# The second mixture in three shares, its placing and its first sums spread over the tile slots

## The chip, the cores and the metric

One Trainium2 chip, one core. The metric is the device time of one launch in microseconds (us). The kernel before took 1114.7 us in the median of three runs (1114.2 to 1117.26). The engines are PE (TensorE), DVE (VectorE), ACT (ScalarE), POOL (GpSimd) and SP (SyncE).

## The reference, cut to what matters

Input: x of 8 sequences x 512 tokens x 128 features, all float32. Four blocks follow one another, each in a frame of layer norms:

```
x = x + LN(memory_attention(LN(x)))
x = x + LN(mixture0(LN(x)))
x = x + LN(state_space(LN(x)))
x = x + LN(mixture1(LN(x)))
```

The change is in mixture1, the last block. With xn the layer norm with gamma and beta, it computes:

```
logits = clip(xn @ router_w.T); probs = clip(softmax(logits))
topk_p, topk_i = top_k(probs, 2)
for each of 8 experts e:
    xe = xn * gate[:, e]                    # 0 unless e is one of the token's two
    g, u = split(xe @ gate_up_w[e].T)       # 2 x 256
    out += (silu(g) * u) @ down_w[e].T      # 256 -> 128
return x + out
```

## The kernel before, in words

The 4096 tokens are 32 tiles of 128 rows; a batch is 4 tiles (512 tokens), so there are 8 batches. A mixture never multiplies a token by an expert that it did not choose. It works through these stages:

- Routing. For each batch the layer norm is finished (DVE, POOL, ACT), the rows are turned and multiplied by the router weights (PE), and the logits are copied out (`logits_out`, L968).
- Placing (`place1`, L1846 on, called from `route_slot_vector`). For one share, that is a run of whole batches, DVE finds the two chosen experts of each token, their weights (`gain`), and with two matmuls of PE that count rows (`rank`, L1152) the place of each token's two rows in a list sorted by expert. It is a chain of about forty short DVE instructions, each waiting for the one ahead (`vdo`). DVE then multiplies the rows by the first weight (`xe[0]`, L1865), ACT by the second (`xe[1]`, L1903).
- Scatter (`scatter_tiles`, L1275). POOL issues two indirect DMAs per tile of 128 tokens, which write its rows into the sorted list in device memory. `moe1_gpsimd` puts two tiles of the first share behind each of the last rounds of routing.
- Tile slots (`experts_tensor`, `experts_scalar`, `experts_vector`). The sorted list of a share has 2 x its tiles + 8 tiles of 128 rows, since each expert's run is rounded up. One slot handles one such tile, as a pipeline over PE, ACT and DVE: in slot s PE turns tile s (L1348), multiplies tile s-1 by gate and up (L1353), turns the hidden rows of tile s-2 (L1361) and multiplies tile s-3 by down (L1369). DVE makes the product (L1405) and copies the result out (L1413). SP loads four tiles at a time (L1432) and stores four (L1436). The first load of a share waits until all its scatters have landed, and stands behind a store of the share ahead.
- Gather (`gather_gpsimd`, L1290). POOL fetches the two results of each tile's tokens with two indirect DMAs, once all tiles of the share are stored. All gathers of mixture1 stand behind all its scatters in POOL's queue.
- Sums (`moe1_vector`, L1878). Per batch: residual + both results, statistics, the last layer norm, the last addition, the store to `out`.

Before, mixture1 has the shares 3 and 5 batches: 32 + 48 = 80 tile slots. The first share is placed in the middle of routing, the second at its end, before the first tile slot of DVE. The sums begin after the last slot. Each engine's program is written out in the order of the Python code; no scheduler moves anything, so an instruction that waits holds all that follow it on its engine.

Of the kernel before, what the change touches and what calls it, by code (L numbers as in the profile page):

```python
# [19 lines left out]
P = 128  # L20
# [29 lines left out]
SHARES = (Shares(4, 4), Shares(3, 5))  # L50
# [56 lines left out]
def build(nc, x_d, packed_d, up0_d, down0_d, up1_d, down1_d, out_d):  # L107
    ctx = ExitStack()
    with ctx:
# [862 lines left out]
        def front_vector(v, gated):  # L972
            branch, fresh = {}, {}
            v.sem_inc(sg("hs_ready"), 1)
            for s in range(EARLY + UP_LAG + 2):
# [16 lines left out]
                if h is not None:  # L992
                    v.wait_ge(sg("lg_out"), SHARES[0].b[h + 1])
                    place0_keys(v, h)
                    for step in PLACING:
                        step(v, 0, h)
            asked_of["memory"] = (branch, fresh)
            v.wait_ge(sg("pr_ready"), 1)
            for h in range(SHARES[0].n):
                weights(v, 0, h)  # L1000
# [109 lines left out]
        def route_slot_vector(v, s):  # L1110
# [4 lines left out]
            if s >= ROUTE_LAG:  # L1115
# [3 lines left out]
                if h is not None:  # L1119
                    v.wait_ge(sg("lg_out"), BATCH + b + 1)  # L1120
                    place1(v, h)

        def route_slot_scalar(act, s, asked, share, second_rows):
# [4 lines left out]
            if 1 <= s <= BATCH:  # L1128
# [5 lines left out]
                h = places_at(1, s - 1, ROUTE_LAG)  # L1134
                if h is not None:
                    second_rows(h)
# [3 lines left out]
            if s == BATCH + 1:  # L1140
                h = places_at(1, BATCH, ROUTE_LAG)
                if h is not None:
                    second_rows(h)
                share(SHARES[1].n - 1)
                second_rows(SHARES[1].n - 1)
# [21 lines left out]
        def route_tensor(pe):  # L1167
            for s in range(BATCH + 1):
# [11 lines left out]
                h = places_at(1, s, ROUTE_LAG)  # L1180
                if h is not None:
                    rank(pe, 1, h)
            rank(pe, 1, SHARES[1].n - 1)
# [5 lines left out]

        def choose(v, dst, n, h):  # L1190
# [6 lines left out]
            vdo(v, nc.vector.tensor_reduce(m32[:, 0, tl], of(t8), AX, ALU.max))  # L1197
            vdo(v, nc.vector.tensor_tensor(of(dst), of(t8), wide(m32[:, 0]), ALU.is_equal))

        def first_choice(v, n, h):
            choose(v, hot[0], n, h)

        def second_choice(v, n, h):
            tl, of, wide = share_of(n, h)
            vdo(v, nc.vector.scalar_tensor_tensor(of(key), of(hot[0]), -3.0e38, of(key), ALU.mult, ALU.add))
            choose(v, hot[1], n, h)
            nc.vector.tensor_tensor(of(hot[2]), of(hot[0]), of(hot[1]), ALU.add).then_inc(sg("hot_ready"), 1)

        def weights(v, n, h):
            tl, of, wide = share_of(n, h)
            for k in range(2):
                vdo(v, nc.vector.tensor_tensor(of(t8), of(hot[k]), of(pr), ALU.mult))
                vdo(v, nc.vector.tensor_reduce(gain[:, k, tl], of(t8), AX, ALU.add))

        def ranked(n, tl, k):

            cols = bank[:, RANK_B[n], (k * TILES + tl.start) * EXPERTS:(k * TILES + tl.stop) * EXPERTS]
            return cols.rearrange("p (t e) -> p t e", e=EXPERTS)  # L1220

        def count_rows(v, n, h):
# [4 lines left out]
            for e in range(EXPERTS):  # L1227
                i = nc.vector.tensor_tensor_scan(csum[:, e, 0:n_t], par("ones", 0, n_t), total[:, :, e], 0.0,
                                                 ALU.mult, ALU.add)
            vdo(v, i)  # L1230
            c8 = of(t8).rearrange("p t e -> p (t e)").rearrange("p (e t) -> p e t", e=EXPERTS)
            vdo(v, nc.vector.tensor_tensor(c8, csum[:, :, n_t - 1:n_t].broadcast_to([P, EXPERTS, n_t]),
                                           par("edge", 0, n_t)[:, None, :].broadcast_to([P, EXPERTS, n_t]), ALU.is_gt))
            vdo(v, nc.vector.tensor_reduce(e8[:, 0, :], c8, AX, ALU.add))
            vdo(v, nc.vector.tensor_tensor_scan(e8[:, 1, :], par("ones", 0, EXPERTS), e8[:, 0, :], 0.0,
                                                ALU.mult, ALU.add))
            vdo(v, nc.vector.tensor_tensor(e8[:, 2, :], e8[:, 1, :], e8[:, 0, :], ALU.subtract))
            vdo(v, nc.vector.tensor_scalar(e8[:, 3, :], e8[:, 2, :], float(P), None, ALU.mult))

        def sorted_places(v, n, h):  # L1240
# [3 lines left out]
            vdo(v, nc.vector.tensor_tensor(of(t8b), csum[:, :, 0:n_t].rearrange("p e t -> p t e"), total, ALU.subtract))  # L1244
# [834 lines left out]
```

## Time and profile before

| | |
|---|---|
| median of three runs | 1114.7 us |
| time of the profiled execution | 1112.87 us |
| its span | 1111.0 us |
| busy: PE / DVE / ACT / POOL | 768.4 / 722.6 / 560.4 / 589.1 us |
| TensorE's granted clock, mean | 0.795 of full speed |
| scatters L1275, both mixtures | 128, mean 974 ns |
| gathers L1290, both mixtures | 128, mean 965 ns |

Spans of engines overlap, so the busy times do not add up to the span. The share of an engine over the whole span mixes stages with different limits; the last 250 us, where the change is, are read by themselves. The profile counts from the start of the span; mixture1's routing lies at about 815 to 887 us, its tile slots at 905 to 1046 us, its last gathers and sums behind them.

### The profile page before, as it was taken

The numbers are of one execution on the slowest core, as the hardware profiler recorded it, in microseconds if no ns is written. First come the engines' busy times: TensorE is split into PE (matmuls) and PEld (weight loads), VectorE is DVE, ScalarE is ACT, GpSimd is POOL, SyncE is SP. The second block draws the span as 40 slices with busy tenths as digits, with TensorE's granted clock in tenths as the row PEclk, the third lists the DMA queues.
The fourth block names the chain that finished last, engine by engine and source line by source line (L and its number), as shares of the span: only waits on it lengthen the run. The fifth ranks groups of instructions, "written<-read, shape, count | busy, mean of one in ns | idle before, by whom it ended". The sixth has DMA issues, their size and how long they took to land. (4 is left out here: it accounts for less than half of the span.)

```text
span 1111.0 us, 15462 instructions
## 1 busy us (share of the span) xinstructions
PE 768.4 (69%) x3624; PEld 436.1 (39%) x3624; DVE 722.6 (65%) x2047; ACT 560.4 (50%) x1299; POOL 589.1 (53%) x639
## 2 busy tenths in 40 slices
PE   3682888656699999756648888888824349999600
PEld 2321555343466666422213333333313326666400
DVE  5657888694343334679569999999958463333533
ACT  1251211372255455357677777777745245455633
POOL 3102343255771171688228888888854767270174
PEclk9686555656899999977759999999965559999855
DMA  9400000000233252410000000000000024342132
GB/s 343 126 1 0 2 0 0 1 1 33 72 119 91 78 136 73 153 27 19 0 0 1 0 0 0 0 0 0 0 1 1 33 73 129 97 127 84 58 80 81
DMA packets 70894, 56.76 MB, mean 51 GB/s; under 512 B 5680, under 2 KB 66096, under 8 KB 70192
## 3 DMA queue, kind: packets, MB, share of 16 engines
q1 hardware_dynamic: 62352, 35.70, 10.9%
q0 software_dynamic: 8192, 16.79, 4.8%
q10 hardware_dynamic: 288, 3.54, 0.7%
q8 instruction: 26, 0.43, 0.2%
q14 instruction: 36, 0.29, 0.1%
HBM read 29.28 MB, written 26.74 MB: 50 GB/s over the span
## 5 line engine op out<-in xcount | busy, mean ns | idle before, releaser
L1290 POOL DMA_INDIRECT big<-made_rows,row_of x128 | 123.5, 965 | 174.0 <-issue 78.9
L1778 POOL TENSOR_TENSOR scratch<-scratch 128x512 f32<-128x512 f32 x128 | 160.7, 1271 | 71.3 <-ACT scratch L1748 36.1
L1405 DVE TENSOR_TENSOR scratch<-scratch,bank 128x256 f32<-128x256 f32 x160 | 67.2, 421 | 171.2 <-ACT scratch L1387 167.2
L1353 PE MATMUL bank<-experts_up,scratch 128*128 x320 | 167.9, 607 | 2.9 <-ACT scratch L1382 2.9
L1275 POOL DMA_INDIRECT sorted_rows<-big,row_of x128 | 124.6, 974 | 66.5 <-issue 36.9
L1692 DVE TENSOR_TENSOR_SCAN scratch<-bank,scratch 128x512 f32<-128x512 f32 x128 | 153.0, 1211 | 0.0
L1796 PE MATMUL bank<-scratch,pk 128*128 128x512 f32 x256 | 137.6, 621 | 1.2 <-POOL scratch L1778 0.4
L207 POOL TENSOR_TENSOR rstd<-var,pow_c 128x4 f32<-128x4 f32 x72 | 78.6, 1092 | 73.0 <-DVE var L190 39.3
L1741 ACT ACTIVATE bank<-big,scratch 128x512 f32 (+1 forms) x128 | 88.4, 691 | 53.9 <-DVE scratch L1692 53.4
L1387 ACT ACTIVATE scratch<-bank 128x256 f32<-128x256 f32 x160 | 61.3, 383 | 95.7 <-PE bank L1353 95.6
L1369 PE MATMUL bank<-experts_down,scratch 128*128 x640 | 98.6, 277 | 0.1
L1369 PEld LDWEIGHTS bank<-experts_down,scratch 128*128 128x128 f32 x640 | 85.0, 193 | 0.5 <-issue 0.5
L1815 PE MATMUL bank<-scratch 96*128 (+1 forms) x128 | 52.4, 410 | 41.6 <-ACT scratch L1744 40.4
L1361 PEld LDWEIGHTS bank<-pk,scratch 128*128 128x128 f32 x320 | 45.5, 143 | 87.0 <-issue 47.9
L1744 ACT ACTIVATE scratch<-bank 128x512 f32<-128x512 f32 x128 | 74.1, 579 | 4.6 <-PE bank L1815 4.4
L1719 DVE TENSOR_TENSOR scratch<-big,bank 128x512 f32<-128x512 f32 x104 | 69.3, 668 | 9.6 <-PE bank L1812 9.3
L902 ACT ACTIVATE big<-big,shift,rstd 128x128 f32<-128x128 f32 x128 | 52.2, 482 | 23.7 <-POOLq L217 23.2
L1361 PE MATMUL bank<-pk,scratch 128*128 128x128 f32 x320 | 62.1, 276 | 1.2 <-DVE scratch L1405 1.2
L1392 ACT ACTIVATE scratch<-bank 128x256 f32<-128x256 f32 x160 | 60.6, 378 | 2.2 <-PE bank L1361 2.2
L1815 PEld LDWEIGHTS bank<-scratch 96*128 96x128 bf16 x128 | 12.7, 99 | 112.3 <-ACT scratch L1744 110.8
L902 ACT ACTIVATE big<-xres,shift,rstd 128x128 f32<-128x128 f32 x96 | 39.3, 481 | 33.8 <-POOLq L217 33.7
L1382 ACT ACTIVATE scratch<-bank 128x128 f32<-128x128 f32 x160 | 44.0, 277 | 24.2 <-PE bank L1348 7.3
(265 smaller groups left out, 1530.8 us busy)
## 6 DMA issues: line engine op xcount, KB each, us to landing
scratch<-sorted_rows SPq DMA_DIRECT2D x40, 256.0 KB
made_rows<-scratch SPq DMA_DIRECT2D x40, 256.0 KB, 2.4
sorted_rows<-zeros SPq DMA_DIRECT2D x1, 3072.0 KB, 29.3
sorted_rows<-zeros SPq DMA_DIRECT2D x1, 2560.0 KB, 21.3
experts_up<-up ACTq DMA_DIRECT2D x1, 2304.0 KB, 10.2
xres<-x SPq DMA_DIRECT2D x4, 512.0 KB, 9.2
sorted_rows<-big,row_of POOLq DMA_INDIRECT x128, 2.2
big<-made_rows,row_of POOLq DMA_INDIRECT x128, 2.6
```

The source lines that it names most:

```text
L207: nc.gpsimd.tensor_tensor(rstd[:, lo:hi], var[:, lo:hi], pow_c[:, lo:hi], ALU.pow).then_inc(p_step, cp.one())
L902: i = nc.scalar.activation(dst[:, t, :], src[:, t, :], ACT.Identity, bias=add[:, t:t + 1], scale=by[:, t:t + 1])
L1275: nc.gpsimd.indirect_dma_start(rows_d[h][:, :], bass.IndirectOffsetOnAxis(ap=row_of[:, k, t:t + 1], axis=0), src[k][:, t, :], None).then_i ...
L1290: nc.gpsimd.indirect_dma_start(dst[k][:, t, :], None, made_d[n][h][:, :], bass.IndirectOffsetOnAxis(ap=row_of[:, k, t:t + 1], axis=0)).the ...
L1353: nc.tensor.matmul(bank[:, GU + o, :], xT2[:, o, :], experts_up[:, e, :], start=True, stop=True).then_inc(sg("gu_done"), 1)
L1361: i = nc.tensor.transpose(bank[:, HT + o, c * P:(c + 1) * P], hb[:, o, c * P:(c + 1) * P], ident)
L1369: i = nc.tensor.matmul(bank[:, YB + o, 0:H], hTb[:, o, c * P:(c + 1) * P], experts_down[:, e, c, :], start=(c == 0), stop=(c == 1))
L1692: nc.vector.tensor_tensor_scan(sta[:, s % 4], da[:, s % 2], db[:, s % 4], 0.0, ALU.mult, ALU.add).then_inc(sg("state_ready"), 1)
L1741: nc.scalar.activation(da[:, s % 2], at_b(dt, b), ACT.Exp, scale=neg_a[:, 1, s:s + 1]).then_inc(sg("da_ready"), 1)
L1744: nc.scalar.activation(cs[:, s % 4], bank[:, CB, :], ACT.Identity).then_inc(sg("cs_ready"), 1)
L1778: nc.gpsimd.tensor_tensor(yc8[:, s % 8], sta[:, s % 4], cs[:, s % 4], ALU.mult).then_inc(sg("yc_ready"), 1)
L1796: nc.tensor.matmul(bank[:, Y_B, :], ident, yc8[:, s % 8], start=(s == 0), stop=(s == STATE - 1)).then_inc(sg("y_summed"), 1)
```

## The change

Mixture1 gets three shares of 2, 4 and 2 batches. Their sorted lists have 24 + 40 + 24 = 88 tiles. Only share 0 is placed within routing, at once (one round earlier than before, as it is shorter). Of shares 1 and 2 only the keys of the softmax are made in routing (`place1_keys`). The placing functions become generators that yield after each instruction, and `place_slot_vector` takes so many steps of them behind the two instructions of each DVE tile slot: 4 steps from slot 0 for share 1, 3 steps from slot 25 for share 2. PE makes the ranks behind its slots 6 and 33, ACT the weighted rows two per slot from slots 11 and 40. The first five batches' residual rows (ACT, from slot 58, six slots per batch) and sums, statistics and moments (DVE, from slot 61) move between the slots. Each placing now ends with the experts of the tiles rather than having them ahead of the weighted rows. PE's turned tile uses one bank instead of two and waits for ACT's copy of the one before it.

```diff
-SHARES = (Shares(4, 4), Shares(3, 5))
+SHARES = (Shares(4, 4), Shares(2, 4, 2))
...
+        PLACE_FROM, PLACE_RATE = {1: 0, 2: 25}, {1: 4, 2: 3}
+        SECOND_FROM, RANK_AT = {1: 11, 2: 40}, {1: 6, 2: 33}
+        NORM_FROM, FINAL_FROM, FINAL_EVERY, FINAL_EARLY = 58, 61, 6, 5
...
                 if h is not None:
                     v.wait_ge(sg("lg_out"), BATCH + b + 1)
-                    place1(v, h)
+                    place1_keys(v, h)
+                    if h == 0:
+                        at_once(place1(v, 0))
...
+                    if n == 1:
+                        need(pe, "xT_in", s, at0)
-                    nc.tensor.transpose(bank[:, XT + m % 2, 0:P], xr[:, m // 4 % 2, m % 4, :], ident).then_inc(sg("x_turned"), 1)
+                    nc.tensor.transpose(bank[:, turned_at(n, m), 0:P], xr[:, m // 4 % 2, m % 4, :], ident).then_inc(sg("x_turned"), 1)
...
+        def place_slot_vector(v, s):
+
+            for h in range(1, SHARES[1].n):
+                if s >= PLACE_FROM[h]:
+                    if h not in placing:
+                        placing[h] = place1(v, h)
+                    for _ in range(PLACE_RATE[h]):
+                        if next(placing[h], "done") == "done":
+                            break
+            final_slot_vector(v, s)
...
+        def final_steps(v, b):
+            four = slice(b * TPB, (b + 1) * TPB)
+            v.wait_ge(sg(f"back{b}"), 2 * 16 * 2 * TPB)
+            v.wait_ge(sg("x_normed"), b + 1)
+            for k in range(2):
+                vdo(v, nc.vector.tensor_tensor(f_res[:, four, :], f_res[:, four, :], xe[k][:, four, :], ALU.add))
+                yield
+            stats(v, f_res, b)
+            yield
+            last_asked[b] = moments(v, b * TPB, (b + 1) * TPB)
+            yield
+
+        def final_slot_vector(v, s):
+
+            b, j = divmod(s - FINAL_FROM, FINAL_EVERY)
+            if 0 <= b < FINAL_EARLY and j < 4:
+                if j == 0:
+                    finals[b] = final_steps(v, b)
+                next(finals[b])
...
-            experts_scalar(act, 1)
+            def place_slot_scalar(s):
+                for h in range(1, SHARES[1].n):
+                    if s >= SECOND_FROM[h]:
+                        if h not in turning:
+                            turning[h] = second_rows(h)
+                        for _ in range(2):
+                            if next(turning[h], "done") == "done":
+                                break
...
-            experts_tensor(pe, 1)
+            experts_tensor(pe, 1, lambda s: [rank(pe, 1, h) for h in range(1, SHARES[1].n) if s == RANK_AT[h]])
```

DVE, the end of the last placing and the first tile slots, in the kernel before: L1405 is a slot's product, L1413 its copy out, L1865 the 20 weighted rows.

```order
L1249 TENSOR_TENSOR scratch<-scratch 128x160
L1250 TENSOR_REDUCE scratch<-scratch 128x20
L1251 CAST row_of<-scratch 128x2x20
L1256 TENSOR_TENSOR scratch<-pk,scratch 128x384
L1258 TENSOR_REDUCE scratch<-scratch 128x48
L1259 TENSOR_SCALAR scratch<-scratch 128x48
L1260 CAST expert_of<-scratch 128x48
L1865 TENSOR_SCALAR big<-big,gain 128x128 x20
L1405 TENSOR_TENSOR scratch<-scratch,bank 128x256 x3
L1413 COPY scratch<-bank 128x128
L1405 TENSOR_TENSOR scratch<-scratch,bank 128x256
L1413 COPY scratch<-bank 128x128
```

All of the placing stands ahead of the first product. DVE, the slots 2 to 4 in the changed kernel, where L1444 is the product, L1452 the copy out, and the rest are steps of share 1's placing:

```order
L1444 TENSOR_TENSOR scratch<-scratch,bank 128x256
L1197 TENSOR_TENSOR scratch<-scratch,pk 128x128
L1200 TENSOR_REDUCE scratch<-scratch 128x16
L1202 TENSOR_TENSOR scratch<-scratch 128x128
L1212 SCALAR_TENSOR_TENSOR scratch<-scratch 128x128
L1444 TENSOR_TENSOR scratch<-scratch,bank 128x256
L1452 COPY scratch<-bank 128x128
L1193 TENSOR_REDUCE scratch<-scratch 128x16
L1195 TENSOR_TENSOR scratch<-scratch 128x128
L1197 TENSOR_TENSOR scratch<-scratch,pk 128x128
L1200 TENSOR_REDUCE scratch<-scratch 128x16
L1444 TENSOR_TENSOR scratch<-scratch,bank 128x256
```

Four steps stand between the copy of one slot and the product of the next, or between two products where no copy stands yet. DVE, around the last slots before, where L1878 are the sums of a batch:

```order
L1405 TENSOR_TENSOR scratch<-scratch,bank 128x256
L1413 COPY scratch<-bank 128x128 x3
L1878 TENSOR_TENSOR big<-big 128x512 x2
L178 BN_STATS st<-big 128x6 x4
L186 BN_AGGR mv<-st 128x2 x4
```

The first sum stands behind the last copy. DVE, the slots 61 to 64 in the changed kernel, where L1926 are the sums of batch 0:

```order
L1452 COPY scratch<-bank 128x128
L1926 TENSOR_TENSOR big<-big 128x512
L1444 TENSOR_TENSOR scratch<-scratch,bank 128x256
L1452 COPY scratch<-bank 128x128
L1926 TENSOR_TENSOR big<-big 128x512
L1444 TENSOR_TENSOR scratch<-scratch,bank 128x256
L1452 COPY scratch<-bank 128x128
L178 BN_STATS st<-big 128x6 x4
L1444 TENSOR_TENSOR scratch<-scratch,bank 128x256
L1452 COPY scratch<-bank 128x128
L186 BN_AGGR mv<-st 128x2 x4
```

Each of the two sums and the statistics stands between a copy and the product of the next slot. The same pattern follows six slots later for the next batch, up to batch 4.

## Rows read from the trace of the kernel before

**Rows 1.** Busy time by stretch: us, then each engine (x instructions), clock, DMA share, GB/s.
```profile
965.00:1040.00 75.00, 75.00 (x409) 50.35 (x408) 27.95 (x90) 42.17 (x136) 22.70 (x24) 0.99 0.35 96
```

**Rows 2.** Chain of waits, tile slots: start us, us, what.
```profile
967.23 0.86 PE bank L1353 x2
...
1039.17 0.86 PE bank L1353 x2
```

**Rows 3.** Timeline, POOL: start us, us, engine line op out<-in [idle before <-releaser].
```profile
899.48 1.03 POOL L1275 DMA_INDIRECT sorted_rows<-big,row_of  x1 [0.30 <-issue]
...
904.34 0.96 POOL L1275 DMA_INDIRECT sorted_rows<-big,row_of  x1 [3.84 <-ACT big L1903]
...
953.72 0.95 POOL L1275 DMA_INDIRECT sorted_rows<-big,row_of  x1 [0.30 <-issue]
...
1049.19 0.94 POOL L1290 DMA_INDIRECT big<-made_rows,row_of  x1 [47.10 <-DMA made_rows<-scratch]
...
1098.53 0.95 POOL L1290 DMA_INDIRECT big<-made_rows,row_of  x1 [0.30 <-issue]
```

**Rows 4.** Timeline, first tile, second share's first tile, last tile.
```profile
901.77 0.93 SPq L1432 DMA_DIRECT2D scratch<-sorted_rows  x2
...
904.75 0.45 PE L1348 MATMUL bank<-pk,scratch 128*128 128x128 f32 x1 [8.47 <-DMA scratch<-sorted_rows]
...
907.21 0.41 ACT L1382 ACTIVATE scratch<-bank 128x128 f32<-128x128 f32 x2
...
910.13 0.42 DVE L1405 TENSOR_TENSOR scratch<-scratch,bank 128x256 f32<-128x256 f32 x1 [3.36 <-ACT scratch L1387]
...
957.58 0.27 PE L1348 MATMUL bank<-pk,scratch 128*128 128x128 f32 x1
...
958.64 1.05 SPq L1432 DMA_DIRECT2D scratch<-sorted_rows  x2
...
961.91 0.30 PE L1348 MATMUL bank<-pk,scratch 128*128 128x128 f32 x1 [2.53 <-DMA scratch<-sorted_rows]
...
1040.54 0.27 PE L1348 MATMUL bank<-pk,scratch 128*128 128x128 f32 x1
...
1042.46 0.28 DVE L1413 COPY scratch<-bank 128x128 f32<-128x128 f32 x1
...
1045.87 0.29 DVE L1413 COPY scratch<-bank 128x128 f32<-128x128 f32 x1 [0.50 <-PE bank L1369]
```

**Rows 5.** Timeline, routing before the tiles, DVE and POOL.
```profile
842.06 0.18 DVE L968 COPY scratch<-bank 128x32 f32<-128x32 f32 x1
...
846.59 0.18 DVE L968 COPY scratch<-bank 128x32 f32<-128x32 f32 x1
...
861.26 1.20 POOL L1275 DMA_INDIRECT sorted_rows<-big,row_of  x1 [13.30 <-DVE big L1865]
...
867.02 1.05 POOL L207 TENSOR_TENSOR rstd<-var,pow_c 128x4 f32<-128x4 f32 x1
...
871.84 1.03 POOL L1275 DMA_INDIRECT sorted_rows<-big,row_of  x1 [0.80 <-POOL shift L211]
...
876.87 1.05 POOL L207 TENSOR_TENSOR rstd<-var,pow_c 128x4 f32<-128x4 f32 x1
...
880.33 1.03 POOL L1275 DMA_INDIRECT sorted_rows<-big,row_of  x1 [0.90 <-POOL shift L211]
```

**Rows 6.** Timeline, placing of 16 tiles in the first mixture, and ACT's weighted rows.
```profile
249.64 0.29 DVE L1198 TENSOR_TENSOR scratch<-scratch 128x128 f32<-128x128 f32 x1
...
249.97 0.29 DVE L1209 TENSOR_TENSOR scratch<-scratch 128x128 f32<-128x128 f32 x1
...
251.57 0.75 DVE L1228 TENSOR_TENSOR_SCAN scratch<-pk,bank 128x16 f32<-128x16 f32 x8 [1.32 <-PE bank L1152]
...
901.36 5.95 ACT L1903 ACTIVATE big<-big,gain 128x128 f32<-128x128 f32 x20 [12.78 <-DVE row_of L1251]
```

**Rows 7.** Timeline, last sum on DVE.
```profile
1101.11 1.42 DVE L1878 TENSOR_TENSOR big<-big 128x512 f32<-128x512 f32 x2 [6.22 <-DMA big<-made_rows,row_of]
```

More of the change, by code:

```diff
@@ L1179, in route_tensor @@
                     logits(pe, 1, b, L0B + b % 2)
[L1180 to L1183, printed above, removed]
+                if places_at(1, s, ROUTE_LAG) == 0:
+                    rank(pe, 1, 0)
         def share_of(n, h):
@@ L1188, in share_of, with at_once @@
             return tl, (lambda a: a[:, tl, :]), (lambda a: a[:, tl, None].broadcast_to([P, SHARES[n].tiles[h], EXPERTS]))
+        def at_once(steps):
+            for _ in steps:
+                pass
         def choose(v, dst, n, h):
@@ L1214, in weights @@
                 vdo(v, nc.vector.tensor_tensor(of(t8), of(hot[k]), of(pr), ALU.mult))
+                yield
                 vdo(v, nc.vector.tensor_reduce(gain[:, k, tl], of(t8), AX, ALU.add))
+                yield
         def ranked(n, tl, k):
-            cols = bank[:, RANK_B[n], (k * TILES + tl.start) * EXPERTS:(k * TILES + tl.stop) * EXPERTS]
+            at = XT + 1 if n == 1 and tl.start else RANK_B[n]
+            cols = bank[:, at, (k * TILES + tl.start) * EXPERTS:(k * TILES + tl.stop) * EXPERTS]
             return cols.rearrange("p (t e) -> p t e", e=EXPERTS)
@@ L1371, in slot, with experts_scalar @@
                     i.then_inc(sg("y_done"), 1)
+                beside(s)
             tiles_on(n, slot)
-        def experts_scalar(act, n):
+        def experts_scalar(act, n, beside=lambda s: None):
             at0 = n * SLOTS
@@ L1381, in slot @@
                     need(act, "gu_done", s - 1, at0)
-                    nc.scalar.activation(xT2[:, m % 2, :], bank[:, XT + m % 2, 0:P], ACT.Identity).then_inc(sg("xT_in"), 1)
+                    nc.scalar.activation(xT2[:, m % 2, :], bank[:, turned_at(n, m), 0:P], ACT.Identity).then_inc(sg("xT_in"), 1)
                 if has(n, s, 1):
@@ L1413, in slot @@
                     nc.vector.tensor_copy(yb[:, k // 4 % 2, k % 4, :], bank[:, YB + o, 0:H]).then_inc(sg("y_out"), 1)
+                beside(s)
             tiles_on(n, slot)
@@ L1865, in place1 @@
                     i = nc.vector.tensor_scalar(xe[0][:, t, :], rows1[:, t, :], gain[:, 0, t:t + 1], None, ALU.mult)
[L1866 removed]
+                    if t == (b + 1) * TPB - 1:
+                        i.then_inc(sg("xe0_ready"), 1)
+                    yield
+            yield from tile_experts(v, 1, h)
+        def final_steps(v, b):
[4 more added lines that the diff above has]
+                vdo(v, nc.vector.tensor_tensor(f_res[:, four, :], f_res[:, four, :], xe[k][:, four, :], ALU.add))
+                yield
+            stats(v, f_res, b)
+            yield
+            last_asked[b] = moments(v, b * TPB, (b + 1) * TPB)
+            yield
+        def final_slot_vector(v, s):
[4 more added lines that the diff above has]
+                next(finals[b])
+        finals = {}
+        def place_slot_vector(v, s):
[7 more added lines that the diff above has]
+            final_slot_vector(v, s)
+        placing = {}
         last_asked = {}
         def moe1_vector(v):
[L1871 removed]
+            experts_vector(v, 1, lambda s: place_slot_vector(v, s))
             for s in range(BATCH + 2):
[L1873 to L1880 removed]
+                if FINAL_EARLY <= s < BATCH:
+                    at_once(final_steps(v, s))
                 if 0 <= s - 1 < BATCH:
```

97 lines of the change are left out of this document (64 added, 33 removed).

## The prediction

> **What bounds the kernel now.** I read four views, in this order. First the busy times by stretch [rows 1]: in the tile slots PE is busy all of the time at a clock of 0.99, DVE 28 of 75 us, POOL less. Second the chain of waits in the slots [rows 2]: it holds PE's gate-and-up matmul 44 slots apart at 967.23 and 1039.17, so 1.635 us per slot, and it is PE alone. Third POOL's timeline [rows 3]: 40 scatters start from 904.34 to 953.72, one per 1.266 us; 40 gathers from 1049.19 to 1098.53, one per 1.265 us. They are strictly serial, so I count them, and behind the last tile POOL is the bound. Fourth the timeline where shares meet [rows 4]: last scatter of share 0 at 899.48, load issued at 901.77 (2.3 later), first tile turned at 904.75 (3.0 later). For the second share the scatters were long done, and PE still stopped: the load stands behind a store, goes out at 958.64, and the tile comes at 961.91, where the pace behind the tile ahead (957.58) asks for 959.2. That is 2.7 us of gap. Then 961.91 to 1040.54 are 47 slots, 78.6 us against 47 x 1.635 = 76.8: another 1.8 us for a slow restart.
>
> The change starts the first tile earlier, adds 8 tiles and one share boundary, and takes 24 gathers from the end (last share 2 batches instead of 5). What matters is when the middle share's 32 scatters can start, as its tiles cannot start before they have landed.
>
> **Routing: the first tile.** Placing share 0 moves one round forward; a round is 846.59 less 842.06 = 4.5 us [rows 5]. Before, the first scatter came 14.7 us after the logits copy at 846.59, at 861.26. Now the share has 8 tiles, not 12: some 32 instructions of 64 instead of 96 elements save 0.035 us each, estimated from 0.29 us at 128 elements [rows 6], 1.2 us; and the tile experts no longer stand ahead of the weighted rows, 1.3 us. So the first scatter comes at 842.1 + 14.7 - 2.5 = 854.3. From there POOL runs one queue: four scatters 5.8 us (861.26 to 867.02), a round of powers 4.8 (867.02 to 871.84), four scatters 5.0 (to 876.87) [rows 5]. There is now one more group of four ahead of the last round of powers: 854.3 + 5.8 + 4.8 + 5.0 + 4.8 + 5.0 = 879.7 instead of 876.87, so routing ends 2.8 us later. The last four scatters begin 3.5 us behind that (880.33 less 876.87) and the fourth starts 3.9 later, at 887.1; load at 889.4, first tile turned at 892.4. That is 12.3 us earlier than 904.75. Before, ACT then copied it only at 907.21, as it was busy with 20 weighted rows until then [rows 4, 6]; now it is free, at 892.9. The first product followed 2.9 us later [rows 4]: 895.8, slot 1 of DVE.
>
> **Placing between the slots.** A step of 128 elements takes 0.325 us from start to start (249.64 to 249.97) [rows 6]. The product and the copy are 0.42 + 0.28 [rows 4], with gaps 0.75 us. Four steps make a slot 2.05 us instead of 1.635, and DVE bounds it. Slot 1 takes 1.9 (PE's slow start), slots 2 to 4 2.05 each; slot 5, with scans, 2.3; slots 6 to 8, with some steps of 8 columns, 1.8, 2.0, 2.05. In slot 5 the count waits for the ranks, which PE makes only at the end of its slot 6: behind the product DVE would be ready 1.4 us on, PE has still the hidden turn, the down matmul and 1.2 us of ranks (249.97 to 251.57, rank and wait [rows 6]); I take 1.5 us. Behind that wait stands DVE's product of slot 6, so the whole pipeline takes it. Slot 9 starts at 895.8 + 17.7 = 913.5 and holds step 37, `row_of`. Steps 38 to 41 are the first batch's rows; ACT's four stand in its slots 11 and 12. Slot 12 is at 913.5 + 1.7 + 2 x 1.635 = 918.5; two rows at 0.3 (20 in 5.95 [rows 6]) and 0.2 behind DVE's product: 919.3. POOL's first of a run starts 0.8 to 0.9 behind what releases it (871.84 and 880.33 [rows 5]): the middle share's first scatter is at 920.1.
>
> Its last starts 31 x 1.266 = 39.2 later; plus 2.3 and 3.0 to 3.3: slot 24 at 964.8. At the slots' own pace PE would have been there at about 937 (12 slots behind slot 12), so it idles some 27 us. What the early start won is given up here. Before, at 961.91, PE had 48 tiles left; now, at 964.8, it has 64.
>
> **From slot 24 to the end.** Restart 1.8. Share 2's placing, 3 steps of 64 elements (0.25 each), fits into the 0.9 us that DVE has free; its rank wait costs again 1.5, ACT's rows 0.4. 40 slots x 1.635 = 65.4. Slot 64 would be at 964.8 + 69.1 = 1033.9; the boundary adds 2.7: 1036.6, and 1.8 behind it. Slot 66 is at 1041.7; its copy ends 2.2 later (1042.46 + 0.28 less 1040.54), the gather starts 3.0 behind that (1049.19 less 1046.16) [rows 3, 4]: 1046.9. POOL is free by then: share 2's 16 scatters run from 999.7 to 1019.9, and share 0's 16 gathers to 1040.2. Batch 0's sum in slot 61, at 1031.3, just meets its gathers (1019.9 + 7 x 1.265 + 2.6 = 1031.3).
> Batch 2's sum stands in slot 73, at 1055.3, but its eighth gather lands at 1046.9 + 8.9 + 2.6 = 1058.3 (2.6 is 1101.11 less 1098.53 [rows 3, 7]). DVE holds there for 3.0 us with the products queued behind it, and PE stops a slot later. Batches 3 and 4 come every 10.1 us against 6 slots = 9.8: 0.6 more. The sums (0.7 each) else fit into the free 0.9 us. The last copy ends at 1053.1 + 3.6 + 14 x 1.635 + 5.6 (1040.54 to 1046.16, last tile to last copy) + 0.3 = 1085.5.
> Then 3.0 to the first of 16 gathers, 15 x 1.265 = 19.0, 2.6 to land, and 9.9 from the last sum to the end (1101.11 to 1111.0): 1120.0.
>
> **The sum in differences:** second share's start +2.9; 16 tiles more behind it +26.2; rank wait +1.5 and ACT +0.4; second boundary +4.5; waits in the sums +3.6; moments at the end +0.3; together +39.4. 24 gathers fewer: -30.4. Net +9.0 on the span of 1111.0. The profiled execution took 1112.87 us, 1.8 below the median of 1114.7; I put the difference on the median: 1123.7.
>
> **Costs at nothing.** The turned tile's single bank: the gate-and-up matmul right behind waits for the same count of ACT's copies, so PE waits one instruction earlier. If ACT were late it costs a turn, 0.27 us. Eight more tiles of zeros written at the start of the kernel and 1 MB more: nothing waits for them for some 200 us. Free end of PE's queue behind routing: it has no rank of a last share there, inside the time given.
>
> **A rule weighed.** The row shows scatters of 1.20 us while DVE multiplies rows (861.26) against 0.95 alone (953.72) [rows 3, 5]. The Trainium skill, "SBUF — State Buffer", section "Who interferes with whom", says that VectorE's two-port modes (single-source copies and scalings) lock GpSimd out of the port that it writes DMA descriptors through. The trace agrees in sign. By the rule the scatters beside share 1's last eight scalings grow; by the row by 0.25 each, 2 us at most, which would make 1126. I leave it out, as at most two or three scatters meet them.
>
> **Bounds.** Placing slots: from 1.635 us (DVE's steps all hidden) to 2.6 (each wait of a step adds a queue delay as large as 0.06). So the first middle scatter lies between 915 and 926. Each rank wait 0 to 2.5. Second boundary 0 to 5. Waits in the sums 0 to 8. First tile: 887.5 (no POOL delay in routing) to 896. Low ends together give some 1104, high ends some 1139; neither set is likely whole.
>
> **Rivals.**
> A, not slower: slots and routing keep their pace. If POOL's extra group delays nothing (-2.8) and is placed 2 us sooner, and the slots with placing run at 1.635 (-4.8), the middle share's first scatter is at 910.5 and the span is 1110.4, median 1114; if also the sums do not wait (-3.6), 1110.5. It decides from a first middle scatter at or before 911. For it: DVE is idle over half of the slots. Against it: 0.75 + 4 x 0.325 exceeds 1.635, and POOL's queue is full there [rows 5]. Chance 0.17, half of it faster.
> B, slower by more: the waits inside the slots act on each other. Each of the five sums holds DVE for 3 us rather than one, and placing slots take 2.6: 9 x 0.5 + 4 x 2.5 = +14.5 us, median 1138. For it: each of DVE's steps now stands between a product and PE's next turn. Against: gathers arrive on a fixed beat, so one wait aligns the rest. Chance 0.15.
> C, the change doesn't do what it says: PE doesn't idle at slot 24, because its tiles start much earlier than I think, so that the 24 gathers fewer count in full and 8 tiles more cost 13. The span is then 1111.0 - 30.4 + 13.1 + 4.5 + 3.6 = 1101.8, the median 1105.5. It would need the scatters to start before 895, where `row_of` isn't there. Chance 0.04.
>
> **How the numbers follow.** My forecast has 0.64, with its own range 1118 to 1130. 0.3% is 3.3 us, about what a measurement of this kernel tells from no change. Slower: 0.64 + 0.15, and a little of A: 0.80. Same: half of A and the low edge: 0.11. Faster: 0.09. The range, which leaves out 2 in 10, is 1113 to 1132.
>
> **What would show it.** Right: first tile near 892; first scatter of share 1 near 920, 32 in a row; PE idle some 27 us before slot 24 near 965, waiting for a load; a gap of 3 us at slot 64; a hold of DVE at the first sum of batch 2; last copy near 1085; 16 gathers behind it. Wrong: a first middle scatter before 911, a PE gap of under 15 us, or a last copy before 1076, which is where break-even lies (30.4 us behind 1046.2).

## The result and the profile after

The changed kernel takes 1130.24 us in the median of four runs (1126.9 to 1131.28), the kernel before 1115.98 (1114.2 to 1118.52) beside it: ratio 1.0122, 95% interval 1.0101 to 1.0143. It is slower by 14.3 us, 1.2%; +9.0 was forecast, with slower at 0.80.

The two profiled executions differ by 1129.5 - 1111.0 = 18.5 us of span, more than the medians. So I first see how much of that lies in the stage that changed. The marker is DVE's last statistics of the state-space block, which both kernels have, one before mixture1. First the kernel before, then the changed one (timeline, DVE; columns as in rows 3):

```profile
815.79 0.87 DVE L1706 BATCH_NORM_STATS2 st<-big 128x6 f32<-128x128 f32 x4
```

```profile
823.99 0.87 DVE L1746 BATCH_NORM_STATS2 st<-big 128x6 f32<-128x128 f32 x4
```

So 8.2 us are there before anything changed has run, and mixture1 takes 1111.0 - 815.8 = 295.2 us before and 1129.5 - 824.0 = 305.5 after: **+10.3 us**. I call that length, from the marker to the end, the mixture's length; it is what the experiments are read by, since whole runs scatter by up to 14 us (the kernel before took from 1106.26 to 1120.16 in 23 runs of one later comparison). Each length comes from one trace. The two traces with the same mixture code, those of the kernel before with and without a third write of zeros (below), have 295.2 and 294.5, so a difference under 1 us tells nothing.

The page of the changed kernel, busy times, the slices of PE, POOL and clock, and the two POOL lines:

```profile
PE 793.5 (70%) x3700; PEld 453.0 (40%) x3700; DVE 732.8 (65%) x2113; ACT 565.1 (50%) x1324; POOL 590.5 (52%) x639
...
PE   3683888556699999755558888888822493698970
...
POOL 2102343346770171787129878887864517137574
...
PEclk9785555657699999967859989998955597799885
...
L1303 POOL DMA_INDIRECT sorted_rows<-big,row_of x128 | 124.6, 974 | 129.2 <-DVE big L1915 40.8
...
L1318 POOL DMA_INDIRECT big<-made_rows,row_of x128 | 124.8, 975 | 125.3 <-issue 83.2
```

A slice is 28.2 us. The hole in PE's row is the 3 in the 34th slice (932 to 960 us): PE waits there for the middle share. The two 2s ahead of it, in slices 30 and 31, are mixture1's routing. The idle time before POOL's scatters L1303 has grown from the 66.5 us that stood at L1275 to 129.2.

The milestones of mixture1, changed kernel (SPq is SP's queue; PE L1385 the turned tile, L1303 a scatter, L1318 a gather, L1452 the copy out, L1926 a sum). They answer to rows 3, 4 and 7:

```profile
898.16 8.86 SPq L1472 DMA_DIRECT2D scratch<-sorted_rows  x3
...
901.07 0.45 PE L1385 MATMUL bank<-pk,scratch 128*128 128x128 f32 x1 [2.45 <-DMA scratch<-sorted_rows]
...
904.59 0.42 DVE L1444 TENSOR_TENSOR scratch<-scratch,bank 128x256 f32<-128x256 f32 x1 [3.99 <-ACT scratch L1425]
...
926.09 0.96 POOL L1303 DMA_INDIRECT sorted_rows<-big,row_of  x1 [29.21 <-DVE big L1915]
...
967.77 0.91 SPq L1472 DMA_DIRECT2D scratch<-sorted_rows  x2
...
970.52 0.45 PE L1385 MATMUL bank<-pk,scratch 128*128 128x128 f32 x1 [27.84 <-issue]
...
1039.07 1.16 SPq L1472 DMA_DIRECT2D scratch<-sorted_rows  x2
...
1044.48 0.45 PE L1385 MATMUL bank<-pk,scratch 128*128 128x128 f32 x1 [4.73 <-issue]
...
1054.89 1.27 POOL L1318 DMA_INDIRECT big<-made_rows,row_of  x1 [9.73 <-DMA made_rows<-scratch]
...
1066.53 0.69 DVE L1926 TENSOR_TENSOR big<-big 128x512 f32<-128x512 f32 x1 [3.67 <-DMA big<-made_rows,row_of]
...
1097.25 0.95 POOL L1318 DMA_INDIRECT big<-made_rows,row_of  x1 [1.90 <-DMA made_rows<-scratch]
...
1119.49 1.42 DVE L1926 TENSOR_TENSOR big<-big 128x512 f32<-128x512 f32 x2 [6.24 <-DMA big<-made_rows,row_of]
```

What is to be seen: the first tile is turned at 901.07, and the middle share's first scatter starts at 926.09, after 29.21 us of idle time. The profile names a weighted row of DVE (L1915) as what ended it, but a scatter waits for the first batch's rows of both engines, and the last of those to end was ACT's (925.31, shown further down). Its 32 scatters last until 966, SP's load goes out at 967.77, and PE, idle for 27.84 us, turns tile 24 at 970.52. The profile writes "issue" as the end of that wait, that is, it shows no releaser; that the wait is for the load follows from the times and from the first experiment. At slot 64 the load goes out at 1039.07 and the tile is there at 1044.48, 5.4 us later, where 3.3 were needed in [rows 4]. At 1066.53 DVE has stood for 3.67 us for gathers of batch 2, with products behind it.

### The profile page after: what moved, and what is told of

It reads as the page before. It is cut to its first block and busy times, and to the rows that moved or that the text cites. A ratio compares the mean times of both kernels' runs of the same rounds, so it can differ in the third digit from the quotient of the medians.

```text
span 1129.5 us, 15826 instructions
## 1 busy us (share of the span) xinstructions
PE 793.5 (70%) x3700; PEld 453.0 (40%) x3700; DVE 732.8 (65%) x2113; ACT 565.1 (50%) x1324; POOL 590.5 (52%) x639
## 3 DMA queue, kind: packets, MB, share of 16 engines
q1 hardware_dynamic: 66528, 37.80, 11.3%
## 5 line engine op out<-in xcount | busy, mean ns | idle before, releaser
L1303 POOL DMA_INDIRECT sorted_rows<-big,row_of x128 | 124.6, 974 | 129.2 <-DVE big L1915 40.8
L1318 POOL DMA_INDIRECT big<-made_rows,row_of x128 | 124.8, 975 | 125.3 <-issue 83.2
L1444 DVE TENSOR_TENSOR scratch<-scratch,bank 128x256 f32<-128x256 f32 x168 | 70.7, 421 | 175.9 <-ACT scratch L1425 165.7
L1390 PE MATMUL bank<-experts_up,scratch 128*128 x336 | 179.3, 617 | 2.4 <-ACT scratch L1420 2.4
L1836 PE MATMUL bank<-scratch,pk 128*128 128x512 f32 x256 | 141.5, 636 | 1.4 <-POOL scratch L1818 0.6
L1425 ACT ACTIVATE scratch<-bank 128x256 f32<-128x256 f32 x168 | 64.5, 384 | 96.0 <-PE bank L1390 95.8
L1406 PE MATMUL bank<-experts_down,scratch 128*128 x672 | 103.8, 277 | 0.1
L1406 PEld LDWEIGHTS bank<-experts_down,scratch 128*128 128x128 f32 x672 | 89.5, 194 | 0.6 <-issue 0.5
L1398 PEld LDWEIGHTS bank<-pk,scratch 128*128 128x128 f32 x336 | 47.8, 144 | 97.4 <-issue 49.6
L1385 PE MATMUL bank<-pk,scratch 128*128 128x128 f32 x168 | 47.4, 283 | 37.8 <-issue 32.6
L1420 ACT ACTIVATE scratch<-bank 128x128 f32<-128x128 f32 x168 | 46.4, 277 | 55.1 <-PE bank L1385 41.7
L1398 PE MATMUL bank<-pk,scratch 128*128 128x128 f32 x336 | 65.9, 279 | 4.1 <-DVE scratch L1444 4.1
L1430 ACT ACTIVATE scratch<-bank 128x256 f32<-128x256 f32 x168 | 63.6, 379 | 5.5 <-PE bank L1398 5.3
L1155 PE MATMUL bank<-pk,big 128*128 128x128 f32 x64 | 17.2, 421 | 59.8 <-DVE big L1883 50.2
```

The lines of the kernel that those rows point to most:

```text
L1303: nc.gpsimd.indirect_dma_start(rows_d[h][:, :], bass.IndirectOffsetOnAxis(ap=row_of[:, k, t:t + 1], axis=0), src[k][:, t, :], None).then_i ...
L1318: nc.gpsimd.indirect_dma_start(dst[k][:, t, :], None, made_d[n][h][:, :], bass.IndirectOffsetOnAxis(ap=row_of[:, k, t:t + 1], axis=0)).the ...
L1390: nc.tensor.matmul(bank[:, GU + o, :], xT2[:, o, :], experts_up[:, e, :], start=True, stop=True).then_inc(sg("gu_done"), 1)
L1398: i = nc.tensor.transpose(bank[:, HT + o, c * P:(c + 1) * P], hb[:, o, c * P:(c + 1) * P], ident)
L1406: i = nc.tensor.matmul(bank[:, YB + o, 0:H], hTb[:, o, c * P:(c + 1) * P], experts_down[:, e, c, :], start=(c == 0), stop=(c == 1))
L1444: nc.vector.tensor_tensor(hb[:, o, :], sgb[:, o, :], bank[:, GU + o, MID:2 * MID], ALU.mult).then_inc(sg("hb_ready"), 1)
```

## The experiments

Each run is compared with the kernel before on the same chip, so ratios of different comparisons can be set side by side, but medians only roughly. The mixture's length is 295.2 us before and 305.5 after.

| kernel | median us | ratio to before (95%) | mixture's length |
|---|---|---|---|
| changed | 1130.24 | 1.0122 (1.0101 to 1.0143) | 305.5 |
| middle share placed at once | 1113.93 | 0.9978 (0.9941 to 1.0014) | 292.2 |
| no sums between slots | 1125.61 | 1.0108 (1.0052 to 1.0163) | 301.5 |
| before, third write of zeros | 1117.71 | 1.0027 (0.9996 to 1.0058) | 294.5 |
| 3-3-2, at once | 1101.6 | 0.9896 (0.9838 to 0.9955) | 283.9 |
| 3-3-2, last share placed early | 1102.1 | 0.9898 (0.9827 to 0.9969) | 282.9 |
| 3-3-2, load not held | 1099.08 | 0.9853 (0.9804 to 0.9902) | 274.6 |
| 3-3-2, both | 1094.03 | 0.9802 (0.9746 to 0.9858) | 274.0 |
| 3-3-2, sums behind | 1107.18 | 0.9923 (0.9891 to 0.9955) | 284.1 |
| 3-3-2, placing strewn | 1108.91 | 0.992 (0.9892 to 0.9948) | 286.2 |
| changed, load not held | 1119.99 | 1.0028 (0.9993 to 1.0064) | 297.6 |

### The middle share placed at once

```diff
-        PLACE_FROM, PLACE_RATE = {1: 0, 2: 25}, {1: 4, 2: 3}
-        SECOND_FROM, RANK_AT = {1: 11, 2: 40}, {1: 6, 2: 33}
+        PLACE_FROM, PLACE_RATE = {1: 0, 2: 25}, {1: 99, 2: 3}
+        SECOND_FROM, RANK_AT = {1: 0, 2: 40}, {1: -1, 2: 33}
...
-                        for _ in range(2):
+                        for _ in range(99 if h == 1 else 2):
...
             route_tensor(pe)
+            rank(pe, 1, 1)
```

> The changed kernel, with one thing undone: the middle share (batches 2 to 5) is placed at once behind routing, ahead of the first tile slot, its ranks and its weighted rows (DVE and ACT) at once too. My theory: the changed kernel is slow because its middle share's first scatter waits for placing steps strewn over ten slots; in its trace it starts at 926.1 and PE stops 27.8 us before slot 24. At once, the 37 steps take some 13 us from 899.5, so the first scatter comes near 914.6, 11.5 us sooner; the first product of the tile slots comes 15 us later than 904.6, but that is slack. PE's stop before slot 24 shrinks to about 3 us, slot 24 comes near 960.5 instead of 970.5, and the median is near 1120 (1117 to 1124). Rival: the tile slots are the bound from the first on, then the 15 us later start costs 10 us or more and the median is at or above 1140.

Timeline of this kernel, the first scatter of the middle share and its first tile on PE:

```profile
910.61 0.95 POOL L1303 DMA_INDIRECT sorted_rows<-big,row_of  x1 [16.21 <-DVE big L1915]
...
952.21 0.91 SPq L1472 DMA_DIRECT2D scratch<-sorted_rows  x2
...
954.98 0.45 PE L1385 MATMUL bank<-pk,scratch 128*128 128x128 f32 x1 [4.13 <-issue]
```

Its marker is at 821.6. So the first scatter is 89.0 us behind the marker, 102.1 in the changed kernel, and slot 24 is 133.4 behind it instead of 146.5: both 13.1 us sooner. PE's idle time at slot 24 is 4.13 us instead of 27.84. The mixture is 13.3 us shorter. The later start of the slots cost nothing that shows: slot 2 is turned 91.9 us behind the marker, 12.1 later than in the changed kernel, and slot 24 still comes sooner. This is the theory's mechanism, and the rival (1140 or more) fell. The size was larger than expected: the median is below the stated 1117 to 1124, as slot 24 came 13.1 us sooner where I had expected 10, and the first scatter 13.1 where I had expected 11.5. The change as a whole can no longer be told from the kernel before.

### No sums between the slots

```diff
-        NORM_FROM, FINAL_FROM, FINAL_EVERY, FINAL_EARLY = 58, 61, 6, 5
+        NORM_FROM, FINAL_FROM, FINAL_EVERY, FINAL_EARLY = 58, 61, 6, 0
```

> The changed kernel with no sums between the slots (all eight batches behind the last slot, as before). My theory: the wait for the gathers of batch 2 inside slot 73 (3.67 us idle of DVE in the changed kernel's trace) and the two small ones go, the last copy comes some 4 us sooner, and the five sums fit behind it beside the last share's 16 gathers: median 1126 (1124 to 1129). Rival: without the early sums DVE has six batches x 3.1 us = 19 us to do while the 16 gathers take 20, and the end comes as late or later: 1130 or more.

The mixture is 4.0 us shorter, the median 1125.61. The hold at slot 73 was a cost, as the theory has it, and the six batches fit beside the last gathers. The gap at slot 64 stayed: 6.2 us from turn to turn against 6.5, so the sums in slots 61 and 62 account for 0.4 us at most of what makes it longer than before's 4.3.

### The kernel before with the third write of zeros

```diff
-            for h, n_s in enumerate(ROW_SLOTS):
+            for h, n_s in enumerate(ROW_SLOTS + [24]):
```

> The kernel before, with the third write of zeros at the start (24 x 128 rows more, 1.5 MB) and nothing else. In the profiled runs the changed kernel is 8.2 us later than before already where mixture1's routing begins. Theory one: the extra writes of zeros cost nothing and the 8.2 us are the spread of executions: 1116, within 2 us of before. Theory two: they disturb the start, and a good part of the 14 us is theirs: 1119 to 1124.

This is a little more than the change writes: the changed kernel has lists of 40, 40 and 24 tiles where before had 40 and 48, so it writes 16 tiles more, this one 24. 1117.71 against 1113.33, but the interval of the ratio reaches from 0.9996 to 1.0058, from nothing to 6 us: unclear. The marker of its trace stands at 822.8, 7.0 us later than in the trace of before. Yet the other kernels that write all three lists have their markers from 810.6 (3-3-2, not held) to 824.0 (changed). So the writes do not force a late marker. Where part of the 8.2 us arises stands in the last section. How much of the remaining median difference (14.3 less 10.3) the zeros make is left open.

### Shares of 3, 3 and 2

```diff
-SHARES = (Shares(4, 4), Shares(2, 4, 2))
+SHARES = (Shares(4, 4), Shares(3, 3, 2))
```

with the edits of the first experiment.

> The changed kernel with shares of 3, 3 and 2 batches and the middle share placed at once behind routing. The number of tile slots stays 88. My theory: share 0 now has 32 slots (52 us) and the middle share only 24 scatters (30 us, done by 932 in the coordinates of before), so PE doesn't stop for them; two boundaries at 4.5 us, 8 tiles more at 1.635 us, no hold in the sums, and the last 16 gathers instead of 40: span 1098.5 against 1111.0 of before, median 1103.5 (1100 to 1109). Rival: the third share itself costs more than it gives (8 tiles, a boundary, longer slots): 1116 or more.

1101.6 us, 11.3 us off the mixture of before, with the same 88 slots as the changed kernel. The third share pays for itself; it was the split and the placing that lost. Slot 32 comes at 959.76, gap 4.1 us from turn to turn, so PE no longer waits for scatters. Four lengths now make a square: with 2-4-2, 305.5 strewn and 292.2 at once; with 3-3-2, 286.2 strewn (below) and 283.9 at once. The split is worth more than the placing, 19.3 us where the placing is strewn and 8.3 where it is done at once.

### The last share placed early

```diff
-        PLACE_FROM, PLACE_RATE = {1: 0, 2: 25}, {1: 99, 2: 3}
-        SECOND_FROM, RANK_AT = {1: 0, 2: 40}, {1: -1, 2: 33}
+        PLACE_FROM, PLACE_RATE = {1: 0, 2: 4}, {1: 99, 2: 3}
+        SECOND_FROM, RANK_AT = {1: 0, 2: 19}, {1: -1, 2: 12}
```

> The kernel with shares 3, 3, 2 and the middle share at once, and the last share's placing from slot 4 instead of 25 (ranks behind slot 12, weighted rows from slot 19). Theory: PE's gap at slot 64 is 6.2 us from turn to turn there but 4.1 at slot 32, as the load at slot 64 runs beside POOL's gathers of share 0 (5.6 us to land against 3.3). Placed early, the last share's 16 scatters follow those of the middle share, share 0's gathers are over before slot 64, and the gap at 64 falls to about 4.1 with a shorter restart: 2 to 3 us less than the 3-3-2 kernel, median about 1099. Rival: the gap at 64 is longer because DVE's sums in slots 61 and 62 make the store late; then it stays at 6.2 and the time too.

The load of slot 64 in the 3-3-2 kernel, where POOL gathers beside it:

```profile
1012.67 1.10 SPq L1472 DMA_DIRECT2D scratch<-sorted_rows  x2
...
1012.74 0.61 PE L1406 MATMUL bank<-experts_down,scratch 128*128 x4
...
1013.99 0.94 POOL L1318 DMA_INDIRECT big<-made_rows,row_of  x1 [0.30 <-issue]
...
1017.76 0.44 PE L1385 MATMUL bank<-pk,scratch 128*128 128x128 f32 x1 [4.42 <-issue]
```

and in this one, where no gather runs from 1001 to 1025:

```profile
1012.81 1.06 SPq L1472 DMA_DIRECT2D scratch<-sorted_rows  x2
...
1016.11 0.30 PE L1385 MATMUL bank<-pk,scratch 128*128 128x128 f32 x1 [2.63 <-issue]
```

From issue to tile 5.1 us beside gathers, 3.3 without. The gap from turn to turn went from 6.2 to 4.4, which is what the theory says and not the rival. The mixture got only 1.0 us shorter, not 2 to 3, and the median of 1102.1 is not below that of the 3-3-2 kernel: no gain is shown. Slot 32 has a gap of 4.7 instead of 4.1 here, with a restart of 3.0 behind it. Its load went out at 955.55 beside the last share's scatters, which now run there, and the tile came 3.7 us later, 3.0 in the 3-3-2 kernel.

### Loads not held

```diff
-                held = 4 * (k + 2) in sh.at
+                held = n == 0 and 4 * (k + 2) in sh.at
```

> The kernel with shares 3, 3, 2 and the middle share at once, and in mixture1 the first load of a share issued ahead of the store, as every other load. Theory: both gaps at share boundaries (4.1 and 6.2 us from turn to turn, 1.635 is the pace) and the slow restarts behind them come from that order alone, since the scatters landed long before: gaps go to 1.6, and 2.5 + 4.6 us and two restarts of 1.0 to 1.8 are saved: 9 us less than the 3-3-2 kernel in the tile slots. The end follows unless POOL's gathers of the middle share become last: they end near 1063 before, and start 4 us sooner too. Median about 1094 (1091 to 1098). Rival: POOL is the bound by then and half of it is lost: 1097 or more.

Timeline, PE's turns around slot 64:

```profile
1009.26 0.27 PE L1385 MATMUL bank<-pk,scratch 128*128 128x128 f32 x1
...
1010.90 0.27 PE L1385 MATMUL bank<-pk,scratch 128*128 128x128 f32 x1
...
1012.53 0.27 PE L1385 MATMUL bank<-pk,scratch 128*128 128x128 f32 x1
```

Around both boundaries every turn comes 1.635 us behind the last; slots 32 and 64 have no gap. The mixture is 9.3 us shorter (expected 9). The median of 1099.08 is above the 1091 to 1098 expected and only 2.5 below the 1101.6 of the 3-3-2 kernel. The trace is that of the fastest of five executions (1086.97 us), so the 9.3 rests on the length alone until the next run, whose trace is an ordinary one.

Both edits together:

> Both of the two before this: last share placed from slot 4, loads of shares not held. Theory: with no held load, the early placing has nothing left to save at slot 64, so it ends with the time of the unheld kernel within 2 us: 1094. If the gathers of the middle share were held up by those of share 0 in POOL's queue, it is 1 to 3 us better than that one.

The length is 274.0 against 274.6, the same; the early placing had nothing left to save, as expected. The median of 1094.03 us, 0.9802 of before, is the lowest of all; from the unheld kernel (0.9853) it can't be told, as the intervals overlap. The kernel before with its loads not held was not run, so how much of these 20 us the third share gives and how much it would gain by this edit alone is open.

### Sums behind, in the 3-3-2 kernel

`FINAL_EARLY` 0 as above.

> The kernel with shares 3, 3, 2 and the middle share at once, with all sums behind the last slot. Theory: here no sum had to wait for its gathers, so taking them out of the slots saves no wait; DVE has six batches at 3.1 us behind the last copy, 19 us against 20 of gathers: the same within 2 us as with them, about 1102. Rival: sums between the slots lengthen the slots (statistics of 0.87 us beside the 0.93 free), then 2 to 4 us are saved.

284.1 us against 283.9: no difference. The median does not bear the expectation out: 1107.18, where the 3-3-2 kernel had 1101.6 in another comparison and within 2 us was expected. The ratios, 0.9923 and 0.9896, have intervals that overlap. By the traces sums between slots neither gain nor cost, if their gathers have landed; in the changed kernel they cost 4.0.

### Strewn placing in the 3-3-2 kernel

The changed kernel with `Shares(3, 3, 2)` alone.

> The changed kernel with only its shares altered, 3, 3 and 2 batches; the placing stays strewn over the slots as in the change (4 steps from slot 0). Theory: strewn placing itself costs little, and what made the change slow is that PE waited for the scatters it delays. Here share 0 gives 32 slots, and the middle share's 24 scatters end before slot 32: PE's gap there is some 4 us, not 28. Against the 3-3-2 kernel placed at once: nine slots longer by 0.3 and one rank wait of 1, less the 2 us that its first tiles started sooner: within 3 us of it, so 1100 to 1106 where before is at 1114, and from the last statistics of the state-space block to the end 284 to 287 us. Rival: strewn placing costs by itself, 292 or more from there to the end, as much as before.

286.2 us, inside the 284 to 287 expected, and 9.0 shorter than before; the median is 7.5 below before's 1116.42, where 8 to 14 was expected. Strewing cost 2.3 us where share 0 has 32 slots, and 13.3 where it has 24 and the middle share 32 scatters. One step was off: the scatters are not all done in time. The last one starts at 962.04 and the load goes out 2.25 us behind it, as it does when scatters release it, so PE still waits some 2 us for them (6.1 from turn to turn at slot 32, 4.1 when placed at once). PE's own idle time there is 4.3 us:

```profile
962.04 0.96 POOL L1303 DMA_INDIRECT sorted_rows<-big,row_of  x1 [0.31 <-issue]
...
964.29 0.91 SPq L1472 DMA_DIRECT2D scratch<-sorted_rows  x2
...
966.92 0.45 PE L1385 MATMUL bank<-pk,scratch 128*128 128x128 f32 x1 [4.30 <-issue]
```

### The changed kernel, loads not held

> The changed kernel (shares 2, 4, 2, strewn placing) with one edit: in mixture1 the first load of a share is issued ahead of the store. Theory: the gap at slot 64 (6.5 us from turn to turn, and 3.1 and some for the next) goes to the pace of 1.635, 6 us of the slots; the stop at slot 24 stays, as it waits for scatters. The sums' hold at slot 73 grows by up to nothing, since their gathers start earlier as well. 5 to 7 us less than the changed kernel: 299 us from the last statistics of the state-space block to the end instead of 305.5, median about 1110 to 1124 by the chip. Rival: the time saved at slot 64 is lost in longer holds of the sums: 303 or more.

297.6 us, 7.9 shorter than the changed kernel, more than the 5 to 7 of the theory. Slot 64 has no gap; the hold at batch 2's sum is 2.98 us instead of 3.67. The stop at slot 24 stayed (29.7 us from turn to turn), as it must. The median of 1119.99 lies in the wide range that was given and can't be told from the kernel before.

## Why the prediction was right, and where it missed

Against the marker, the times of the forecast and of the trace are (815.8 and 824.0 taken off):

| milestone | forecast | measured |
|---|---|---|
| first tile turned | 76.6 | 77.1 |
| middle share's first scatter | 104.3 | 102.1 |
| slot 24 | 149.0 | 146.5 |
| slot 64 | 220.8 | 220.5 |
| middle share's first gather | 231.1 | 230.9 |
| last copy ends | 269.7 | 269.8 |
| last share's first gather | 272.7 | 273.3 |
| end | 304.2 | 305.5 |

**The main step held.** PE idles 27.84 us before slot 24 (27 forecast) for scatters that placing delayed; the first experiment moves the placing alone and gets 13.3 us back. Counting 32 scatters at 1.266 and 40 slots at 1.635 us was enough. The pace of 1.635 held with the turned tile's single bank (28 slots from 992.17 to 1037.95), so that term was rightly put at nothing.

**Placing between the slots: too dear.** I took 2.05 us for a slot with four steps. DVE in the changed kernel, slots 7 and 8:

```profile
916.43 0.42 DVE L1444 TENSOR_TENSOR scratch<-scratch,bank 128x256 f32<-128x256 f32 x1
...
916.77 0.28 DVE L1452 COPY scratch<-bank 128x128 f32<-128x128 f32 x1
...
916.97 0.16 DVE L1255 TENSOR_SCALAR scratch<-scratch 128x8 f32<-128x8 f32 x1
...
918.22 0.42 DVE L1444 TENSOR_TENSOR scratch<-scratch,bank 128x256 f32<-128x256 f32 x1
...
920.04 0.42 DVE L1444 TENSOR_TENSOR scratch<-scratch,bank 128x256 f32<-128x256 f32 x1
```

From product to product (918.22 to 920.04) it is 1.82 us. The product and the copy hold the engine for 0.54 us (916.43 to 916.97), not for 0.75: the copy starts 0.34 behind the product and the first step 0.20 behind the copy, each before the one ahead has ended. I had added durations where instructions that don't wait for one another overlap. The wait for the ranks left DVE idle 0.95 us, and I had taken 1.5. From the first product to that of slot 9 it took 15.45 us (904.59 to 920.04), not 17.7. With a first product 0.6 us later than forecast and 0.5 less from slot 9 to 12 this makes the 2.2 us by which the first scatter was early. The last step was right: the scatter follows ACT's fourth weighted row (its end, 925.31, is 0.78 ahead of the scatter at 926.09):

```profile
922.98 0.69 ACT L1985 ACTIVATE big<-big,gain 128x128 f32<-128x128 f32 x2
...
924.62 0.69 ACT L1985 ACTIVATE big<-big,gain 128x128 f32<-128x128 f32 x2
```

**The second boundary: too cheap.** Forecast 4.5 us; the gap at slot 64 is 6.5 from turn to turn, 4.9 over the pace, where the boundary of before had 2.7, and the next is 3.1, 1.4 over it. That is 6.3 us, outside the stated 0 to 5, and not holding the load gave 7.9 us of the mixture. I had taken the size from the one boundary in the trace of before, where no gathers run beside the load; here POOL's gathers do, and it is 5.4 us from issue to tile instead of 3.3. This and the early scatter cancelled: slot 24 came 2.5 us before its time and slot 64 only 0.3. That the end is within 1.3 us of the forecast is in this part luck.

**The hold in the sums** was forecast as 3.0 us at slot 73 and measured as 3.67; all waits and what followed from them cost 4.0 (forecast 3.6). The 0.6 us for batches 3 and 4 did not come: no idle time stands before their sums.

**The size as a whole.** Mixture1 lost 10.3 us, forecast 9.0. The median lost 14.3. The forecast had no term for the rest: it took the span of one profiled execution as if all before mixture1 were equal, when 8.2 us there differ between two executions. The range (1113 to 1132) held 1130.24 near its upper end. Three small sums in the text don't come out: a delay of 0.06 on each of four steps makes a slot of 2.3 us, not 2.6; the zeros are 16 tiles more, not 8 (the 1 MB is right); and half of A and all of C make 0.125 for faster, not 0.09.

**Rivals.** A needed a first scatter at 911 in the time of before, 95 us behind the marker; it came at 102.1. B needed slots of 2.6 us and a hold in each of the five sums; the slots took at most 1.94 but for the one with the rank wait (2.88), and one sum of the five held. C needed PE to find its tiles at slot 24, and it stood idle.

**A rule weighed.** The prediction took a scatter of 1.20 us while DVE multiplies rows for a sign of the lock that the Trainium skill, "SBUF — State Buffer", section "Who interferes with whom", tells of. The trace of before doesn't bear that out elsewhere. DVE's 20 weighted rows run there from 902.73 to 906.77 without a break, and the two scatters that lie wholly within them took 0.96 (904.34, in [rows 3]) and 1.08 us:

```profile
902.73 4.04 DVE L1865 TENSOR_SCALAR big<-big,gain 128x128 f32<-128x128 f32 x20
...
905.60 1.08 POOL L1275 DMA_INDIRECT sorted_rows<-big,row_of  x1 [0.30 <-issue]
```

In the changed kernel a single scatter met a weighted row between the slots, that of 926.09, and it took 0.96 us. The longest one, in routing, had no weighted row beside it:

```profile
867.33 1.41 POOL L1303 DMA_INDIRECT sorted_rows<-big,row_of  x1 [0.30 <-issue]
```

So the term was rightly left out; beside weighted rows the scatters of these rows lose 0.12 us at most, not 0.25. What lengthens those in routing was not tried.

## What to carry to other kernels

An early start of one stage is worth nothing if the supply of the next share is serial and starts late: count the transfers that stand between (here 32 at 1.266 us) and choose the share ahead so that its work (24 or 32 slots of 1.635 us) covers them. Place the work that releases a long serial queue before the work that merely fills an engine, and hold no load behind a store that it doesn't need: that order alone was worth 7.9 us at one boundary (2-4-2) and 9.3 at two (3-3-2). When a trace is compared with another, take a marker just ahead of the change and read the lengths behind it.

## What the runs showed of the hardware

Whole executions of one kernel differ by up to 14 us (1106.26 to 1120.16), and part of the difference arises in stages that no edit touched. One such place is TensorE's clock ahead of the first mixture's tiles. Three groups of 16 matmuls, in code that is the same, run in the kernel before, then in the changed one:

```profile
294.16 3.55 PE L1036 MATMUL bank<-experts_down,scratch 128*128 128x128 f32 x16 [1.69 <-ACT big L1016]
298.49 2.02 PE L1036 MATMUL bank<-experts_down,scratch 128*128 128x128 f32 x16 [0.78 <-ACT big L1016]
301.29 2.02 PE L1036 MATMUL bank<-experts_down,scratch 128*128 128x128 f32 x16 [0.78 <-ACT big L1016]
```

```profile
297.18 3.75 PE L1036 MATMUL bank<-experts_down,scratch 128*128 128x128 f32 x16 [1.69 <-ACT big L1016]
301.71 3.75 PE L1036 MATMUL bank<-experts_down,scratch 128*128 128x128 f32 x16 [0.78 <-ACT big L1016]
306.25 3.75 PE L1036 MATMUL bank<-experts_down,scratch 128*128 128x128 f32 x16 [0.78 <-ACT big L1016]
```

The granted clock of the stretches around them, again before and then after (columns as in rows 1; the last but two is the clock, 1.00 for 2.4 GHz and 0.50 for 1.2):

```profile
287.10:297.40 10.30, 7.02 (x19) 4.44 (x20) 1.49 (x3) 1.51 (x2) 7.86 (x9) 0.50 0.13 52
297.40:311.00 13.60, 9.30 (x55) 6.56 (x55) 4.65 (x13) 7.26 (x16) 10.27 (x11) 1.00 0.31 101
```

```profile
289.60:310.10 20.50, 15.14 (x54) 11.96 (x54) 3.20 (x5) 2.77 (x5) 15.63 (x17) 0.50 0.27 81
```

Sixteen of these matmuls take 2.02 us at 2.4 GHz and 3.75 at 1.2. Before, the clock rose at 297.4, in the first group; after, it stayed low until 310.1, behind the third. The changed kernel is 3.0 us behind at the start of the first group and 6.7 at the end of the third (310.00 against 303.31), so 3.7 us arise here; the rest of the marker's 8.2 us arises elsewhere and is not traced. PE had the same idle times ahead of the groups in both traces (1.69, 0.78 and 0.78 us), so these don't tell the two apart, and why the clock rose in one and not in the other is open. It doesn't go with the edits: all three groups take 3.75 us in six of the twelve traces, that of the kernel before with the third write of zeros among them, the last two take 2.02 in two and all three in four.

A held load of 256 KB, which SP sends out 0.4 to 0.5 us ahead of another one, took 5.0 to 5.5 us from issue to its first use beside POOL's row gathers, 3.7 beside its scatters (3-3-2, last share placed early, slot 32) and 2.6 to 3.3 without either. Loads that go out one at a time beside gathers landed 2.9 to 5.4 us after their issue in the traces, so gathers don't set a fixed price. It is still a cause for placing a held load where no gathers run, or for issuing it ahead of its need.
